# GNN + linear attention + routed experts: edge rounds over skewed sorted tails, key sums over rows, and a new order of steps

### What is the reference?

```python
xn = layernorm(x)                                   # 2500 x 256
# gnn: 42500 edges, gate g (E,256), features e (E,54)
f1 = e @ w_f1a @ w_f1b * g;   f2 = f1 * g
h1 = leaky(((segsum(xn[src] * f1, dst) @ c1_wl + c1_bl + xn @ c1_wr) @ lin1_w) + lin1_b)   # h2 alike from f2
gnn = graphnorm(concat([h1, h2]) @ cat_w + cat_b)
# mix: linear attention, 8 heads of 32
q = elu(xn @ wq + bq) + 1;  k = elu(xn @ wk + bk) + 1;  v = xn @ wv + bv
kv = einsum('lhd,lhe->hde', k, v);  k_sum = k.sum(rows)
mix = (q @ kv / (q @ k_sum + 1e-6)) @ wo + bo
x = x + gnn + mix
# ffn: graph attention scores route each row to 2 of 4 experts
y = layernorm(x);  h = y @ W_gat                    # 4 heads x 4 experts
src, dst = edge_index (131072 edges over 8192 nodes) + self loops
ee = exp(leaky(a_src[src] + a_dst[dst]) - max of dst)
agg = segsum(h[src] * ee / segsum(ee), dst) + b_gat
g = softmax of the top 2 of layernorm(agg).mean(heads)
x = x + sum over e of g[e] * (gelu(y @ W1[e] + b1[e]) @ W2[e] + b2[e])
```

### What does the change do?

Front: only keys are projected per tile. In place of key-times-value sums, the sum of row-times-key products is formed, and the value weights are applied once behind it; the value bias enters by the summed keys. The filter fold comes first, the four other folds get buffers of their own, and the edge loads no longer wait for them. Dense stage: the first leaky step stands ahead of the packing of keys, and three blocks hold 5 sort steps each. The first 72 sorted keys of a partition stay. The next 48 go to DRAM and are read back skewed, so that column j of partition q comes from partition q + 2j (of the 128, which are stored twice); each partition sorts its new 48 keys again. Expert stage: 12 rounds are written out, from step 3 on, with 88 counted columns each; the number of rounds behind them is worked out from the largest live tail, or, where a partition holds more than 120 live keys, from its excess, with at least 4 rounds.

```diff
-ROUNDS = NC * (NEXP - 1)
+ROUNDS = 12
+LEAD = 3
+STEPS = NC * (NEXP - 1)
 DW = 500
 DH = N // DW
-QT = 18
+QT = 22
 SAFE = 16.0
-SORTS = 4
-SORTED = SORTS * (NC - 1)
+SORT_BLOCKS = (0, 5, 5, 5, 0)
+SORTED = sum(SORT_BLOCKS)
+EVEN = 72
+TAIL = 8 * SORTED - EVEN
...
+        tail = cnt_a[:, 0:TAIL]
+        tail_live = cnt_a[:, TAIL:2 * TAIL]
...
-            sp.dma_start(cols[:, 0:2 * CMU], vecs).then_inc(weights_loaded[1], 16)
-            sp.dma_start(wq_s, wq.rearrange("(k p) n -> p k n", p=P)).then_inc(weights_loaded[1], 16)
-            sp.dma_start(wo_s, wo.rearrange("(k p) n -> p k n", p=P)).then_inc(weights_loaded[1], 16)
+            sp.dma_start(wf1[0:64, 0:54], wf1aT).then_inc(weights_loaded[1], 16)
+            sp.dma_start(wf1[0:64, 54:54 + C], wf1b).then_inc(weights_loaded[1], 16)
             sp.dma_start(nrel[:, :, :].bitcast(I32), dst.rearrange("c p t -> p c t")).then_inc(destinations_loaded, 16)
-
-            sp.dma_start(wlr, wlrT.rearrange("w (k p) n -> p w k n", p=P)).then_inc(weights_loaded[2], 16)
+            sp.dma_start(cols[:, 0:2 * CMU], vecs).then_inc(weights_loaded[2], 16)
+            sp.dma_start(high[:, 3 * CT * 2 * C + 2 * CT * WIN:][:, 0:6 * C].rearrange("p (w k n) -> p w k n", w=3, k=2),
+                         wlrT[0:3].rearrange("w (k p) n -> p w k n", p=P)).then_inc(weights_loaded[2], 16)
+            sp.dma_start(wlr[3], wlrT[3].rearrange("(k p) n -> p k n", p=P)).then_inc(weights_loaded[2], 16)
             sp.dma_start(linw, lin.rearrange("b (k p) n -> p b k n", p=P)).then_inc(weights_loaded[2], 16)
-
-            sp.dma_start(wf1[0:64, 0:54], wf1aT).then_inc(weights_loaded[2], 16)
-            sp.dma_start(wf1[0:64, 54:54 + C], wf1b).then_inc(weights_loaded[2], 16)
-            sp.dma_start(cat_s, catw.rearrange("(k p) n -> p k n", p=P)).then_inc(weights_loaded[2], 16)
-            sp.dma_start(b1c[:, :], b1).then_inc(weights_loaded[2], 16)
+            sp.dma_start(wq_s, wq.rearrange("(k p) n -> p k n", p=P)).then_inc(weights_loaded[3], 16)
+            sp.dma_start(wo_s, wo.rearrange("(k p) n -> p k n", p=P)).then_inc(weights_loaded[3], 16)
+            sp.dma_start(cat_s, catw.rearrange("(k p) n -> p k n", p=P)).then_inc(weights_loaded[3], 16)
+            sp.dma_start(b1c[:, :], b1).then_inc(weights_loaded[3], 16)
...
-            sp.wait_ge(folds_multiplied, 3)
             with sp.Fori(0, npass) as p:
...
+            sp.wait_ge(tails_sorted, 1)
+            for i in range(2):
+                sp.dma_start(tails_d[P * i:P * i + P, :], kbuf[:, EVEN:EVEN + TAIL]).then_inc(tails_stored, 16)
+            sp.wait_ge(tails_stored, 32)
+            skewed = bass.AP(tails_d.tensor, 0, [[TAIL, P], [2 * TAIL + 1, TAIL]])
+            sp.dma_start(tail, skewed, allow_slow_non_contiguous=True).then_inc(tails_loaded, 16)
...
             def kv_sum(t):
+
                 pe.wait_ge(k_feature_ready, t + 1)
                 for c in range(2):
-                    ins = pe.matmul(bank[6 + c][:, 0:P + 1], kexp[0:NB, t % KV, P * c:P * c + P],
-                                    vrow[0:NB, t % KV, c, :], start=(t == 0), stop=(t == T - 1))
+                    ins = pe.matmul(bank[6 + c][:, 0:C], rows_n[0:NB, t, P * c:P * c + P], kexp[0:NB, t % KV, :],
+                                    start=(t == 0), stop=(t == T - 1))
                 ins.then_inc(kv_summed, 1)
 
 
             for t in range(T):
                 pe.wait_ge(transposes_copied, 2 * NC if t >= 2 else 2)
+                if t == 0:
+                    pe.wait_ge(filter_copied, 1)
                 if t >= KV:
 
                     pe.wait_ge(kv_taken, t - KV + 1)
                 for k in range(2):
-                    ins = pe.matmul(bank[(4, 5, 2, 3)[t % KV]][0:NB, :], xT[:, k, NB * t:NB * t + NB], wkv_s[:, k, :],
+                    ins = pe.matmul(bank[(4, 5, 2, 3)[t % KV]][0:NB, 0:C], xT[:, k, NB * t:NB * t + NB], wkv_s[:, k, 0:C],
                                     start=(k == 0), stop=(k == 1))
                 ins.then_inc(kv_multiplied, 1)
                 if t >= 2:
...
             kv_sum(T - 2)
             kv_sum(T - 1)
 
-            pe.wait_ge(weights_loaded[1], 16 * 3)
-            pe.wait_ge(weights_loaded[2], 16 * 6)
-
+            pe.wait_ge(weights_loaded[2], 16 * 4)
             pe.wait_ge(kv_taken, T)
-            pe.matmul(bank[0][0:54, 0:C], wf1[0:64, 0:54], wf1[0:64, 54:54 + C],
-                      start=True, stop=True).then_inc(folds_multiplied, 1)
-            for w in range(4):
+
+            def fold(w, b):
                 for mm in range(2):
                     for k in range(2):
-                        ins = pe.matmul(bank[1 + w][:, C * mm:C * mm + C], wlr[:, w, k, P * mm:P * mm + P],
+                        ins = pe.matmul(bank[b][:, C * mm:C * mm + C], wlr[w][:, k, P * mm:P * mm + P],
                                         linw[:, w // 2, k, :], start=(k == 0), stop=(k == 1))
-            ins.then_inc(folds_multiplied, 1)
+                ins.then_inc(folds_multiplied, 1)
+
+            fold(0, 0)
+            fold(1, 1)
+            pe.wait_ge(keys_summed, T)
+            for c in range(2):
+                ins = pe.matmul(bank[5][:, c:c + 1], key_sum[0:NB, P * c:P * c + P], vone[0:NB, :], start=True, stop=True)
             for b in range(2):
                 for mm in range(2):
                     for k in range(2):
-                        ins = pe.matmul(bank[5][:, 2 * b + mm:2 * b + mm + 1], linw[:, b, k, P * mm:P * mm + P],
+                        ins = pe.matmul(bank[5][:, 2 + 2 * b + mm:3 + 2 * b + mm], linw[:, b, k, P * mm:P * mm + P],
                                         col(CBL1 + b, k), start=(k == 0), stop=(k == 1))
             ins.then_inc(folds_multiplied, 1)
-
-            pe.wait_ge(folds_copied, 3)
+            pe.wait_ge(row_sums_copied, 1)
+            for c in range(2):
+                for k in range(2):
+                    ins = pe.matmul(bank[4][:, P * c:P * c + P], row_sums[:, k, P * c:P * c + P],
+                                    wkv_s[:, k, C + P * c:C + P * c + P], start=(k == 0), stop=(k == 1))
+            ins.then_inc(values_applied, 1)
+            fold(2, 6)
+            fold(3, 7)
+            pe.wait_ge(weights_loaded[3], 16 * 4)
...
                 if with_round:
-                    quarter(r - 1, 0)
+                    quarter(r - LEAD, 0)
+                else:
+
+                    pe.wait_ge(tables_ready, 1)
                 for h in range(2):
 
                     pe.wait_ge(expert_taken, r * 2 + (h + 1))
                     results(e, r, h)
                     if with_round and h == 0:
-                        quarter(r - 1, 1)
-                        quarter(r - 1, 2)
+                        quarter(r - LEAD, 1)
+                        quarter(r - LEAD, 2)
                 if with_round:
-                    quarter(r - 1, 3)
+                    quarter(r - LEAD, 3)
+
 
             for e in range(NEXP - 1):
                 pe.wait_ge(expert_weights_loaded[e % 2], 32 * (e // 2 + 1))
                 if e == 0:
-                    step(0, 0, False)
-                with pe.Fori(0 if e else 1, NC) as n:
+                    with pe.Fori(0, LEAD) as n:
+                        step(0, n, False)
+                with pe.Fori(0 if e else LEAD, NC) as n:
                     step(e, n)
 
             e = NEXP - 1
             pe.wait_ge(expert_weights_loaded[e % 2], 32 * (e // 2 + 1))
-            step(e, 0)
-            pe.wait_ge(tables_ready, 2)
+            step(e, 0, False)
...
-            act.wait_ge(last_arguments, 1)
-            act.activation(own_exp[0:NB], own_exp[0:NB], ACT.Exp).then_inc(last_functions, 1)
-            act.activation(last_exp[0:NB], last_exp[0:NB], ACT.Exp).then_inc(last_functions, 1)
-            for e in range(NEXP - 1):
-                with act.Fori(0, NC) as n:
-                    for h in range(2):
-                        gelus(e, n + e * NC, h)
-                    exponents(n + e * NC)
+            for s in range(STEPS):
+                for h in range(2):
+                    gelus(s // NC, s, h)
+                if s == LEAD - 1:
+                    act.wait_ge(last_arguments, 1)
+                    act.activation(own_exp[0:NB], own_exp[0:NB], ACT.Exp).then_inc(last_functions, 1)
+                    act.activation(last_exp[0:NB], last_exp[0:NB], ACT.Exp).then_inc(last_functions, 1)
+                if s >= LEAD - 1:
+                    exponents(s - LEAD + 1)
...
+                dve.wait_ge(k_feature_ready, t + 1)
+                if t:
+                    dve.wait_ge(keys_summed, t)
+                    TT(key_sum[0:NB, :], key_sum[0:NB, :], kexp[0:NB, t % KV, :], ALU.add).then_inc(keys_summed, 1)
+                else:
+                    dve.tensor_copy(key_sum[0:NB, :], kexp[0:NB, 0, :]).then_inc(keys_summed, 1)
 
             for t in range(T):
                 dve.wait_ge(kv_multiplied, t + 1)
...
 
                     dve.wait_ge(kv_summed, t - KV + 1)
```

(189 more changed lines are left out.)

41 lines of the change are left out of this document (26 added, 15 removed).

### Where does the old version spend its time?

The page is one execution under the profiler, slowest core; times in us unless marked ns, Lnnn a source line. Parts: engine busy times, 40 slices in busy tenths (PEclk is TensorE's granted clock), DMA queues, the critical chain, the costliest instruction groups (busy, mean ns, idle before and its releaser), DMA issues.

```text
span 1126.9 us, 16929 instructions
## 1 busy us (share of the span) xinstructions
PE 1004.8 (89%) x5122; PEld 621.1 (55%) x5122; DVE 807.9 (72%) x1603; ACT 447.7 (40%) x917; POOL 591.1 (52%) x613
## 2 busy tenths in 40 slices
PE   4988899898998998998799677979999999998895
PEld 3563344343443443444344376757877887777584
DVE  6656888878878888786867492357766757656688
ACT  3334556555565564562121422322332332332341
POOL 0146777676776775771000002777777777765021
PEclk9997999899999997999899856889999999999898
DMA  9337777777677776783100001000100021111002
GB/s 221 102 89 237 218 235 240 215 220 225 212 229 217 229 233 202 218 263 108 38 0 0 0 22 13 6 6 6 43 6 5 6 43 6 6 5 5 2 18 73
DMA packets 116576, 118.94 MB, mean 106 GB/s; under 512 B 36378, under 2 KB 103974, under 8 KB 116518
## 3 DMA queue, kind: packets, MB, share of 16 engines
q1 hardware_dynamic: 92198, 72.34, 21.3%
q0 software_dynamic: 24320, 45.91, 16.4%
HBM read 112.79 MB, written 5.41 MB: 105 GB/s over the span
## 4 chain that ended last, share of the span: by engine, by line
PE 46%; DVE 18%; POOL 16%; issue 12%; ACT 4%; DMA 3%; DVEq 1%; SPq 0%; ACTq 0%; POOLq 0%
PE psum L735 9%; POOL high L598 7%; POOL high L600 6%; PE psum L722 5%; PE psum L853 4%; PE psum L864 4%; PE psum L784 3%; PE psum L651 3%; DVE x_rows L1654 3%; PE psum L833 3%; POOL high L567 3%; DVE psum L1253 3%; PE psum L776 2%; PE psum L769 2%; PE psum L745 2%
## 5 line engine op out<-in xcount | busy, mean ns | idle before, releaser
L567 POOL DMA_INDIRECT high<-xn_rows,srci x336 | 318.4, 948 | 152.8 <-issue 105.8
L735 PE MATMUL psum<-high 128*64 128x512 f32 x672 | 198.8, 649 | 1.3 <-DVE high L1261 1.3
L598 POOL DMA_INDIRECT high<-source_rows,high x128 | 129.8, 1014 | 46.4 <-issue 46.4
L853 PE MATMUL psum<-xT,high 128*128 (+1 forms) x640 | 145.2, 386 | 9.4 <-ACT high L1066 9.4
L722 PE MATMUL psum<-filter_weights,shared 54*128 54x256 f32 x672 | 115.6, 428 | 38.9 <-DVE high L1261 33.9
L600 POOL DMA_INDIRECT high<-dest_rows,high x128 | 125.8, 983 | 43.1 <-issue 42.2
L1261 DVE TENSOR_TENSOR high<-psum,high 128x1024 f32<-128x1024 f32 x96 | 104.1, 1084 | 61.1 <-ACT high L1003 60.7
L864 PE MATMUL psum<-high 128*125 128x256 f32 x640 | 145.5, 382 | 0.0
L1003 ACT ACTIVATE high<-high 128x1024 f32<-128x1024 f32 x96 | 91.0, 948 | 128.3 <-DVE high L1257 128.3
L853 PEld LDWEIGHTS psum<-xT,high 128*128 128x128 f32 x640 | 125.8, 197 | 26.1 <-ACT high L1066 7.1
L722 PEld LDWEIGHTS psum<-filter_weights,shared 54*128 54x128 f32 x672 | 69.6, 198 | 121.4 <-DVE high L1261 85.6
(11 more groups left out here) (242 smaller groups left out, 1256.6 us busy)
## 6 DMA issues: line engine op xcount, KB each, us to landing
high<-in_ea SPq DMA_DIRECT2D x48, 896.0 KB, 5.9
shared<-in_ea SPq DMA_DIRECT2D x96, 108.0 KB
high<-xn_rows,srci POOLq DMA_INDIRECT x336
high<-in_w SPq DMA_DIRECT2D x8, 512.0 KB, 4.8
x_rows<-in_x SPq DMA_DIRECT2D x5, 448.0 KB
xn_rows<-low SPq DMA_DIRECT2D x5, 448.0 KB
out_rows<-x_rows SPq DMA_DIRECT2D x5, 448.0 KB
high<-source_rows,high POOLq DMA_INDIRECT x128
```

The source lines that it names most:

```text
L567: pool.indirect_dma_start(gath[j % DEPTH][:, t, :], None, xn_rows_d, bass.IndirectOffsetOnAxis(ap=srci[:, j, t:t + 1], axis=0)).then_inc(s ...
L598: pool.indirect_dma_start(sources[b][:, t, :], None, source_rows_d, bass.IndirectOffsetOnAxis(ap=index[b][:, 0, t:t + 1], axis=0)).then_in ...
L735: ins = pe.matmul(bank[j % 2][g, :], sel[j % 2][:, t, :], msgs[j % DEPTH][:, t, :], start=(t < 2), stop=(t >= CT - 2), skip_group_check=True)
L853: ins = pe.matmul(bank[mm][:, 0:HALF], W1s[e % 2][:, k, P * mm:P * mm + P], xT[:, k, bass.ds(n * NW + h * HALF, HALF)], start=(k == 0), st ...
```

### What were the times without the change?

| quantity | value |
|---|---|
| time, median of 3 | 1128.14 us |
| profiled execution, its own time | 1128.7 us |
| its span | 1126.9 us |
| busy PE / DVE / ACT / POOL | 1004.8 / 807.9 / 447.7 / 591.1 us |
| indirect gathers of the expert stage (POOL L598, L600) | 128 + 128, 129.8 + 125.8 us |
| PE busy in 540:580, 580:620, 620:640 | 34.15, 40.00, 16.07 us |
| PE busy and granted clock in 680:700, 700:720, 720:760 | 15.20 at 0.66, 16.59 at 0.83, 31.24 at 0.87 |
| first expert product on PE (L853) | 689.47 us |
| queue q1: packets, share of 16 engines | 92198, 21.3% |

### Faster or slower?

Change in run time: -5.9%.

| | before | after |
|---|---|---|
| median | 1127.71 us (10 runs) | 1060.73 us (9 runs) |
| lowest to highest | 1123.18 to 1129.01 | 1054.42 to 1064.07 |
| profiled span | 1126.9 us | 1061.5 us |

The ratio is 0.9412, with a 95% interval of 0.939 to 0.9433: 66 to 67 us less. The prediction was 1075 us with a range of 1056 to 1096.

The account below looks back on a forecast made before the run. TensorE was taken to set the pace mostly, with GpSimd's gathers close behind in the expert stage. Sum: 1128 - 12 (front) + 2 (dense stage) - 43 (expert stage) = 1075 us, range 1056 to 1096.

Parts of the forecast that it names:

- minus 12 for the front: Front: shorter key and sum products take 8 us off, edge loads not waiting for folds hide most of 5.5 us; 12 off.
- plus 2 for the dense stage: Dense stage: earlier first leaky step frees some of 6 us TensorE idle, against a 16 us skewed reload; net 2 us added.
- minus 43 for the expert stage: Expert stage: 12 rounds under TensorE's steps, GpSimd gathering 13 rounds for 16; with clock losses 43 us off.
- the wait for the first two rounds is filled by three steps: Start of expert stage: three expert steps fill TensorE's wait for the first two gathered rounds; no separate size given.
- 4 steps of 13.7 and 12 of 21 are 307 us: Expert stage: TensorE's steps, 12 of them with rounds, take 307 us, from near 690 to near 998 us.
- what was taken off for a low clock: Expert stage: clock losses were allowed for in the 43 us gain; no separate size given.
- the skewed reload costs about 16 us, partly exposed: Dense stage: reloading 6,144 4-byte elements at 42 ns a packet over 16 engines takes 16 us, partly behind the last dense block.
- The way to a slower kernel: Expert stage: a partition above 120 live edges adds three rounds, each near 23 us: about 1144 us; slower, chance 0.04.

### Why was the prediction right, and where its terms were off?

The direction and the size were right: 1075 us forecast, 1060.73 measured, inside the range of 1056 to 1096. The sum was made of minus 12 for the front, plus 2 for the dense stage and minus 43 for the expert stage; the traces show minus 7.9, minus 5.7 (message loop and dense stage together) and minus 51.6. So 67 us went where 53 were forecast: the front was taken 4 us too high, and the other two terms 8 and 9 us too low. That the total lies no further off is in part luck, as the first error cancels some of the others.

**The main cause** is that TensorE no longer waits for GpSimd's gathers in the expert stage, and that three rounds are gone from it. From the first expert product to the last tile product the stage takes 316.8 us in place of 368.4. With the old order of rounds put back alone (15 rounds from the second expert step on, one behind them) the kernel took 1109.09 us and this stage 365.6 us. With 12 rounds, but behind one expert step in place of three, it took 1086.42 us and the stage 341.0 us. So, taken in this order, the three rounds fewer gave 24.6 us of the stage and the two additional lead steps 24.2 us. TensorE's busy time in these three kernels is 988.0, 972.0 and 968.9 us: most of the first half was work, nearly all of the second was waiting. With the old order and half the gathers left out, every product kept, the kernel took 1082.69 us in one run and the stage 336.4 us, 29.2 less: that much of the old order had been waiting for gathers.

**The step "the wait for the first two rounds is filled by three steps" held.** With the old order put back, TensorE waits once for 14.0 us and once for 7.4 us in the first 100 us of the stage; in the changed kernel the view of its waits there is empty. A gather comes every 1.25 us on GpSimd and a round has 16, so two rounds take 40 us by estimate; the three expert steps without a round took 43.0 us (674.20 to 717.19). The kernel before waited there for 17.0 us, of which 6.7 were no wait for a round: ScalarE had the exponentials of the last row ahead of its first GELUs and stood there for the load of that row.

**The step "4 steps of 13.7 and 12 of 21 are 307 us" held for the work; what was taken off for a low clock was too much.** The steps of the changed kernel took 309.3 us (674.20 to 983.49). The 12 steps with a round took 252.7 us (717.19 to 969.84), 21.05 each. The steps without a round took 13.7 us each, but the first 15.7: its first 32 products took 8.78 us in place of 6.75, while the granted clock was 0.80 on average in 670 to 690 us. That is a loss of 2 us. The prediction's sum came to 47.6 us (1059.64 less 1012, its 998 being 690 and 307 within 1 us), and it kept 43 of them. From 690 to 850 us the granted clock is 1.00, the higher of its two levels. In the kernel before it stood at 0.74 in 690 to 710 and 0.83 in 730 to 750, around the waits, and with 12 rounds behind one step, where the waits are back, at 0.66 in 690 to 710. The busy times by stretch of the changed kernel (PE, PEld, DVE, ACT, POOL, then the granted clock, DMA share and GB/s):

```profile
690.00:710.00 20.00, 20.00 (x96) 17.78 (x95) 3.08 (x9) 7.04 (x15) 15.12 (x17) 1.00 0.09 6
710.00:730.00 20.00, 19.90 (x129) 16.69 (x128) 11.53 (x36) 8.64 (x16) 15.29 (x16) 1.00 0.09 6
```

The rest of the difference is the last round's tile products, which I put 14 us behind the last step. They begin at 983.49 us and the last starts at 990.9, 7.4 us later. The last gather had been issued at 957.4, so the rows were there, and VectorE had made the first two tiles during the last step (970.4 to 971.8 us).

**The step that the skewed reload costs about 16 us, partly exposed, failed.** I priced 6,144 elements of 4 bytes at the mean of all packets, 42 ns over 16 engines. The chain of the changed kernel shows the store and the reload:

```profile
610.96 1.55 DMA tails<-shared
612.53 5.13 DMA shared<-tails
```

The reload took 5.13 us, a third of the estimate, and next to none of it shows in the time: with store, reload and second sort left out, the first graphnorm activation came at 626.7 us against 627.1, in one run. TensorE's last dense block ran meanwhile:

```profile
614.74 6.87 PE L838 MATMUL psum<-high,low 128*128 128x500 f32 x16
```

The chain of waits lays these microseconds on VectorE and the DMA, since VectorE ends last by a little; TensorE's last block is nearly as long. With the reload the sorting ends at 623.3 us; without it VectorE waited until 622.8 for that block's results, 5.86 us long. The Trainium skill, on the page "DMA: Bandwidth & Descriptors", section "Rules for kernel authors", says that a strided last dimension lowers to one descriptor per element. The trace agrees in number: the hardware queue q1 carried 98,662 packets after and 92,198 before, 6,464 more, where 6,144 elements and the 2 x 128 rows of the store would make 6,400. So the number of pieces was right in the prediction, and the price of one was not. What the reload buys is large: without it 15 rounds run in place of 13, the last two uncovered, and the kernel took 1101.92 us.

The same term forecast 2 us more for the dense stage, and from the last message product to graphnorm it took 113.7 us in place of 119.0 (521.8 to 640.8 before, 513.4 to 627.1 after). Beside the hidden reload stands the earlier first leaky step: TensorE's wait between 540 and 560 us was 5.85 us long before and 1.45 after, and the 16 products that had followed it took 6.87 us in place of 8.64. This is read from the two traces; no run had the leaky step alone put back.

**The front was taken too high, at 12 us for 7.9.** I had reckoned 8 us for shorter products of keys and sums, at 0.4 us for each of 20 tiles, and most of 5.5 us for an edge load that had waited for the folds. The products did get shorter (0.87 and 0.86 us a tile in place of 1.72 and 0.45), but from 44 to 60 us the chain runs through VectorE, which places the edge windows, clears memory and now also sums the keys; the key sums end at 65.09 us where they ended at 69.06. The edge load is now issued with the loads from 49.01 us on, in place of 78.98, and holds up nothing. In its place ScalarE's copy of the last fold (75.16 us) and the edge masks behind it hold the first message product until VectorE has the second message, so only a part of the 5.5 us came through: from the end of the key sums to the first message product it is 20.3 us in place of 24.2. This reading of the front rests on the two traces alone; no run took the front apart. The start of the message products moved by some us between runs with the same front: in the four experiments the first one came at 82.9, 83.2, 86.0 and 86.2 us. Its exact size is open by that much.

**The way to a slower kernel did not arise.** By the prediction a partition with more than 120 live edges would have run three more rounds. 104 gathers of each table show that one round stood behind the twelve.

### What carries over to other kernels?

When one engine prepares data for another in rounds, look at how much the first round costs before the second can use it, and put that much independent work ahead of the first use: here two expert steps moved from behind the rounds to ahead of them gave 24 us with the same instructions on every engine. Balancing ragged work over partitions before it is cut into rounds can be worth a trip through DRAM: here 7 us of store and reload and 6 us of sorting hid behind TensorE, all but less than 1 us, and saved two uncovered rounds of 20 us each. When the chain of waits shows a DMA on the path, check whether another engine is busy to the same point before counting it as cost.

### What did the runs show of the hardware that I had not expected?

A load of 6,144 separate 4-byte elements into 128 partitions took 5.13 us, 0.83 ns an element, while the mean packet of that queue was worth 42 ns on one of 16 engines (2.6 ns an element at 16 engines). GpSimd's gathers kept nearly the same pace in every kernel here: 940 ns at least each, 1.25 us from one to the next in most stretches and 1.33 on average between 690 and 1000 us of the changed kernel. In the chains of waits the rows of the last gather of a round landed 2.2 to 3.2 us after its start. The Trainium skill, on the page "DMA: Bandwidth & Descriptors", section "Anatomy of one DMA — SWDGE (gpsimd) path", gives about 2.0 us plus the bytes' time for one DMA from GpSimd. The landing times here, for a few KB each, lie 0.2 to 1.2 us above that.
